# A recommendation tower: weights loaded later, and one table look-up moved from the head into tile 0's step

**Profiler page.** How to read it: one execution, slowest core, us unless ns; L and a number is a source line. 1 busy time by engine, 2 the same in 40 slices (tenths; PEclk the granted TensorE clock), 3 DMA queues, 4 the chain that set the end, 5 groups by cost and what they waited for, 6 DMA issues and landing times.

```text
span 407.0 us, 7529 instructions
## 1 busy us (share of the span) xinstructions
PE 377.5 (93%) x2861; PEld 340.7 (84%) x2861; DVE 288.6 (71%) x581; ACT 205.7 (51%) x409; POOL 283.0 (70%) x299
## 2 busy tenths in 40 slices
PE   2867879898999999999999999999999999999997
PEld 1656769898889888998899988988889889878886
DVE  2984879999786788768986887777887685244210
ACT  3895617273626354463635446363544637555533
POOL 8877777777777777777777777777777777774000
PEclk9996989999999999999999999999999999999999
DMA  7992122424332434225142342324342251443120
GB/s 207 280 270 73 48 54 52 89 68 114 68 75 64 89 89 90 57 70 120 53 87 66 78 106 63 77 67 89 87 93 56 68 121 52 89 91 91 36 45 10
DMA packets 62729, 35.59 MB, mean 87 GB/s; under 512 B 51616, under 2 KB 56441, under 8 KB 62685
## 3 DMA queue, kind: packets, MB, share of 16 engines
q0 software_dynamic: 9280, 19.02, 17.9%
q1 hardware_dynamic: 52694, 15.44, 17.6%
q10 hardware_dynamic: 720, 0.66, 0.6%
HBM read 29.33 MB, written 5.76 MB: 86 GB/s over the span
## 4 chain that ended last, share of the span: by engine, by line
PE 80%; DVE 7%; POOL 5%; issue 3%; ACT 2%; DMA 2%; POOLq 0%; DVEq 0%
PE ring L496 23%; PE table_out L459 14%; PE table_out L460 12%; PE mlp L512 10%; PE mlp L520 7%; PE ring L481 5%; DVE one_hot L714 4%; PE mlp L514 3%; POOL looked_up L414 3%; DVE z L732 3%; PE spread_ids L425 2%; PE mlp L524 2%; POOL rows L414 2%; DMA rows<-in_tbl,idx 2%; ACT ct L596 1%
## 5 line engine op out<-in xcount | busy, mean ns | idle before, releaser
L414 POOL DMA_INDIRECT rows<-in_tbl,idx x272 | 258.9, 952 | 82.9 <-issue 82.0
L714 DVE TENSOR_SCALAR one_hot<-spread_ids,row_no 125x256 fp32r<-125x256 f32 x476 | 190.4, 471 | 2.9 <-PE spread_ids L425 1.5
L459 PE MATMUL table_out<-one_hot,tab_hi 125*128 125x256 f32 x472 | 124.7, 299 | 9.8 <-ACT one_hot L591 4.4
L460 PE MATMUL table_out<-one_hot,tab_lo 125*128 125x256 f32 x472 | 118.3, 286 | 0.0
L732 DVE COPY z<-ring 108x416 f32<-108x416 f32 x64 | 57.9, 904 | 79.1 <-PE ring L496 78.0
L496 PEld LDWEIGHTS ring<-ct 128*108 128x108 f32 x1024 | 105.2, 175 | 9.0 <-issue 4.6
L496 PE MATMUL ring<-ct 128*108 128x104 f32 x1024 | 108.2, 259 | 1.9 <-DVE ct L736 1.0
L459 PEld LDWEIGHTS table_out<-one_hot,tab_hi 125*128 125x128 f32 x472 | 90.8, 192 | 18.5 <-issue 6.1
L460 PEld LDWEIGHTS table_out<-one_hot,tab_lo 125*128 125x128 f32 x472 | 90.9, 193 | 0.0
L601 ACT COPY z<-ring 108x416 f32<-108x416 f32 x64 | 58.3, 910 | 52.0 <-PE ring L496 49.2
L578 ACT COPY looked_up<-table_out 128x256 f32<-128x256 f32 x59 | 22.5, 381 | 72.4 <-PE table_out L460 72.2
(11 more groups left out here) (40 smaller groups left out, 173.6 us busy)
## 6 DMA issues: line engine op xcount, KB each, us to landing
z_dram<-z SPq DMA_DIRECT2D x64, 87.8 KB
rows<-in_tbl,idx POOLq DMA_INDIRECT x272, 2.5
z<-in_tbl SPq DMA_DIRECT2D x9, 448.0 KB
pairs<-z_dram SPq DMA_DIRECT2D x14, 117.0 KB
pairs<-z_dram SPq DMA_DIRECT2D x7, 104.0 KB
w_sb<-in_W_top SPq DMA_DIRECT2D x1, 702.0 KB
dense_t<-in_dense_cols ACTq DMA_DIRECT2D x5, 128.0 KB, 2.3
w_sb<-in_W_top SPq DMA_DIRECT2D x1, 512.0 KB
```

The lines of the kernel that those rows point to most:

```text
L414: pool.indirect_dma_start(gathered_rows(t, f), None, tables[table], bass.IndirectOffsetOnAxis(ap=idx[:, t, table:table + 1], axis=0)).then ...
L459: pe.matmul(table_bank(q), tab_hi[0:CROWS, k, c, :], hot, start=(c == 0), stop=False)
L460: pe.matmul(table_bank(q), tab_lo[0:CROWS, k, c, :], hot, start=False, stop=(c == CHUNKS - 1)).then_inc(one_hot_used, 1)
L714: dve.tensor_scalar(one_hot[:, (q * CHUNKS + c) % OH_BUFS, :], ids_bank(q)[0:CROWS, q % 2, :], row_no[0:CROWS, c:c + 1], None, ALU.is_equa ...
```

**Old kernel.**

| what | before |
|---|---|
| time, median of 3 | 409.76 us (408.56 to 410.62) |
| the profiled execution's own time | 408.84 us |
| its span | 407.0 us |
| TensorE (PE) busy | 377.5 us, 93% |
| VectorE (DVE) busy | 288.6 us, 71% |
| ScalarE (ACT) busy | 205.7 us, 51% |
| GpSimd (POOL) busy | 283.0 us, 70% |
| granted TensorE clock, mean | 0.987 |

**Task.**

```python
e = jnp.stack([tbl_0[ids[:, 0]], ..., tbl_25[ids[:, 25]]], axis=1)   # 2048 x 26 x 128
combined = jnp.concatenate([e, r_dense_x[:, None, :]], axis=1)       # 27 features
interact = jnp.einsum('bfd,bgd->bfg', combined, combined)
z = interact[:, _TRIU_I, _TRIU_J]                                    # 351 pairs
h = jnp.concatenate([z, r_dense_x], axis=1)                          # 479
h = jnp.maximum(h @ W_top1 + b_top1, 0.0)                            # 512
h = jnp.maximum(h @ W_top2 + b_top2, 0.0)                            # 256
y = h @ W_top3
```

**Modification.** Of the eight head look-ups TensorE does seven; the eighth (number 7) comes after tile 0's first products. Its comparisons stay in the head. The later look-ups are spread anew over the gaps. Tile 0's unit 1 is transposed after look-up 5 and not 4, and copied after the comparisons of table 6 and not 5; ScalarE copies unit 2 and the dense columns ahead of its comparisons of table 7. On SyncE's queue the ids of tiles 1 to 15 follow table 5 and not table 1, with one dense block instead of three; the other two and the weights wait until tile 0's transposes are done. ScalarE's wait for the weights moves to tile 2.

```diff
+FIRST_LOOKUPS = HEAD_LOOKUPS - 1
...
-    return min(LOOKUPS, HEAD_LOOKUPS + -(-n * (LOOKUPS - HEAD_LOOKUPS) // gaps))
+    return min(LOOKUPS, FIRST_LOOKUPS + -(-n * (LOOKUPS - FIRST_LOOKUPS) // gaps))
...
                 load_table(sp, k)
-                if k == 1:
+                if k == RAW_BUFS - 1:
                     sp.dma_start(idx[:, 1:TILES, :], ids[:, 1:TILES, :]).then_inc(idx_loaded[1], 16)
-                if k == 4:
-                    for r in range(DENSE_BUFS):
-                        sp.dma_start(dense_t[:, r, :], dense_cols[:, r * BLOCK:(r + 1) * BLOCK]).then_inc(
-                            dense_loaded[r], 16)
+                    load_dense(0)
+
+            sp.wait_ge(ring_filled, UNIT_NO["T", 0, NT - 1] + 1)
+            for r in range(1, DENSE_BUFS):
+                load_dense(r)
...
-            for q in range(HEAD_LOOKUPS):
-                if q == 7:
-                    pe.wait_ge(ids_converted, 2)
+            for q in range(FIRST_LOOKUPS):
                 look_up(q)
                 if q == 2:
                     transposes(0, 0)
-                if q == 4:
+                if q == 5:
                     transposes(0, 1)
-                if q == 6:
-                    transposes(0, 2)
+            transposes(0, 2)
             transposes(0, 3)
+            pe.wait_ge(ids_converted, 2)
...
                     read_table(k - 1)
+                if k == HEAD_LOOKUPS - 1:
+                    read_transposed(0, 2)
+                    place_dense(0).then_inc(placed, 1)
                 compare(k, ACT_CHUNKS[0])
                 compare(k, ACT_CHUNKS[1])
...
-                if k == HEAD_LOOKUPS - 1:
-                    read_transposed(0, 2)
-            place_dense(0).then_inc(placed, 1)
-            read_table(HEAD_LOOKUPS - 1)
             act.wait_ge(lo_made, NO)
-            act.wait_ge(weights_loaded, 16 * 6)
             for t in range(TILES):
                 nxt = t + 1
+                if t == 2:
+                    act.wait_ge(weights_loaded, 16 * 6)
...
-                if k == 5:
+                if k == 6:
                     read_transposed(0, 1)
             dve.wait_ge(lo_made, NO)
             read_transposed(0, 3)
-            for q in gap_lookups(0, 0)[:1]:
-                compare_table(q)
...
                     for q in [*gap_lookups(t, g)[1:], *gap_lookups(t, g + 1)[:1]]:
-                        compare_table(q)
+                        if q >= HEAD_LOOKUPS:
+                            compare_table(q)
```

More of the change, by code:

```diff
@@ L350, in load_pairs, with load_dense @@
                     pairs_loaded[b % 2], 16)
+            def load_dense(r):
+                sp.dma_start(dense_t[:, r, :], dense_cols[:, r * BLOCK:(r + 1) * BLOCK]).then_inc(dense_loaded[r], 16)
             def store_y(b):
```

**Estimate beforehand.** TensorE, nearly always busy from about 100 us, left only head idle to win; of some 4.5 us lead, GpSimd's gather issue would let 0 to 1.5 us stay. Forecast 408.8 us, range 406.0 to 410.9.

**After the run.** The kernel now needs 1.5% more time.

| what | before | after |
|---|---|---|
| time, median | 409.75 us (408.03 to 410.63, 6 runs) | 414.77 us (413.51 to 417.55, 6 runs) |
| ratio, 95% interval | | 1.0146 (1.0117 to 1.0175) |
| the profiled execution's own time / its span | 408.84 / 407.0 us | 416.76 / 414.9 us |
| TensorE busy | 377.5 us | 380.4 us |
| VectorE busy | 288.6 us | 288.4 us |

A forecast was written before the change was run, and what follows sets the result against it.

The forecast's parts named there:

- the head's lead: Tile 0's products begin near 44 us instead of 48.60; TensorE then leads by some 4.5 us for equal work, alone giving 405.
- The emptier queues: Early on, fewer loads ahead of the gathers might let GpSimd issue sooner, adding a little to the gain.
- the loads would free the early gathers: Tile 0's second transposes lose their 2.15 us wait, as 1.7 MB of weights and dense columns no longer precede the gathers.
- the look-up carried through tile 2: One look-up more through tile 2, 2 us of TensorE and more of VectorE, may use up even the 1.5 us lead.
- GpSimd's pace: A gather every 1.25 us leaves slack of 2.6 and 1.5 us at tiles 2 and 3; at most 1.5 us lead passes.
- The way to the other side: Gather waits lower TensorE's clock and the deferred look-up lands where VectorE paces: 2.5 us net loss, 412.3; slower chance 0.10.

**Why the prediction was wrong.**

**The main cause.** The kernel was forecast at 408.8 us, no real change, and took 414.8 beside 409.75 of the kernel before (1.2% more by the medians, 1.46% by the ratio of the record). Some two thirds of the loss come from two even-first pairs of look-ups (an even one and the next odd one in one step of the schedule) that the new spread formula puts into tile 2 and tile 7, where TensorE has no slack: the second look-up begins with a spread of ids (two matmuls that write the ids of the next two look-ups) into the bank that VectorE is still comparing from, and TensorE stands 2.11 and 2.13 us and in the profiled execution then runs at the half clock (1.2 and not 2.4 GHz) for about 3 us each time (from 107 to 110 us the view gives the granted clock as 0.50, the third number from the end):

```profile
107.00:110.00 3.00, 3.00 (x12) 2.73 (x12) 2.05 (x6) 0.37 (x1) 2.39 (x3) 0.50 0.26 66
```

With only those two pairs made odd-first (one look-up each kept back by a step) the changed kernel took 411.36 us, 0.42% over the kernel before instead of 1.46%. That is 3.4 us less between the medians, 4.3 us by the ratios, and 5.3 us between the profiled spans, 4.9 of them in the two stretches with the pairs. With only the new spread put into the kernel before, that one took 416.46 us, 1.98% more; in its profile the pairs hold at most 3.5 of 6.5 us, and waits for gathers with the slower clock behind them the rest, so this run alone doesn't show the pairs' price.

**The step that failed first: the head's lead.** The prediction let tile 0's products begin near 44 and gave TensorE 4.5 us of lead at equal work. The products began 2 us later than that, and then ran slower. The emptier queues were to let GpSimd issue sooner, if anything. GpSimd had more long issues in its first 37 us, and issued tile 0's last gather at 41.62 and not 40.17; TensorE waited 2.90 and 1.04 us for rows, and the products began at 46.10. Windows of the changed kernel show what the prediction left out (length, busy us of TensorE's matmuls, its weight loads, VectorE, ScalarE and GpSimd, each with its count, granted clock, share of the DMA engines, GB/s):

```profile
41.00:46.00 5.00, 2.45 (x10) 1.65 (x10) 2.87 (x5) 2.54 (x4) 3.78 (x5) 0.59 0.15 40
46.00:50.00 4.00, 3.90 (x21) 3.93 (x22) 0.68 (x1) 2.08 (x4) 3.08 (x4) 0.50 0.85 227
50.00:52.00 2.00, 2.00 (x10) 1.71 (x10) 0.22 (x1) 0.26 (x1) 1.39 (x3) 0.50 1.03 294
```

The granted clock is at half from 46 to 52 us, under tile 0's products (3.18 us for 1.74) and the look-up that the change had moved behind them. VectorE is busy 0.90 of the 6 us from 46 to 52: the ids for the next two look-ups are spread inside that moved look-up, so its comparisons start at 52.37 us where they had started at 48.18. The first row is the kernel before, the second the changed one:

```profile
48.18 3.19 DVE L714 TENSOR_SCALAR one_hot<-spread_ids,row_no 125x256 fp32r<-125x256 f32 x8
```

```profile
52.37 6.36 DVE L718 TENSOR_SCALAR one_hot<-spread_ids,row_no 125x256 fp32r<-125x256 f32 x16 [2.16 <-PE spread_ids L431]
```

Waiting was in the prediction; its price in clock stood only in the way to the slower side, and VectorE's later start in neither sum. Of the lead nothing was left: tile 1's first transposes came 1.5 us earlier with a look-up of 2.1 us still owed, so 0.6 us late at equal work. A lead of zero alone would have left the forecast at the old 409.8 us, inside its range. With the new head, three look-ups in tile 0's first step and the rest of the schedule as before, the kernel took 0.6% longer, but an even-first pair stands in that first step, with a wait of 2.63 us that the changed kernel doesn't have. That the loads would free the early gathers was right, and that this alone brings nothing was measured: 409.22 beside 409.36 us.

**The step that was mis-priced: the look-up carried through tile 2.** The prediction gave it 2 us of TensorE and let it use up at most the 1.5 us of lead that passes GpSimd; what it does to the order of the look-ups was put at nothing, and tile 7 did not appear. In its place the runs showed a wait of 2.11 us in tile 2 and one of 2.13 us in tile 7, with the half clock behind both in the profiled execution: the stretch of tile 2 took 28.0 us and 26.0 with the pair odd-first, that of tile 7 29.0 and 26.1. The prediction counted look-ups ("one look-up more through tile 2") and did not list them. The formula with 56 instead of 55 look-ups to spread over 51 steps moves every later step that holds two. Listing them needs only the program, and the kernel before showed the price of an even-first pair: the 3.01 us wait for VectorE in tile 0, which the prediction read as a cost of the head.

**The step that held, but bound little: GpSimd's pace.** It was to take back the lead at tiles 2 and 3. The changed kernel never had that lead, and its transposes came 0.7 us and 5.6 us after the rows' landing (86.35 against 83.16 + 2.5, 112.56 against 104.37 + 2.6). Where a kernel did come early the limit was there, issue and 2.5 us: the kernel before with the new spread waited 2.54 us before 65.75 and 2.74 us before 86.97 for gathers issued 2.5 us earlier, and the kernel with odd-first pairs waited 0.76 us before 106.65 for one issued at 104.14. The limit itself moved, as GpSimd's long issues put tile 2's sixteenth gather at 84.42 in the one and not at 82.39. This step was right about the chance of a gain, and said nothing of a loss: in the kernel before with the new spread the granted clock was 0.59 from 88 to 92 us after the second wait, and at equal work it was 2.9 us behind by tile 3's first transposes.

**The way to the other side** was named as clock falls and a deferred look-up in VectorE's stretch, 2.5 us. Clock and VectorE were indeed the actors, but mostly behind a wait of the program that was not seen, and twice; that the direction of this way was right is in part luck.

**Open.** The rest over the kernel before with the pairs turned, 0.42%, was not split by a run. In that kernel's profile it is 0.7 us behind at equal work at tile 3's first transposes, then come 0.76 and 0.16 us of waits for gathers and one odd-first pair more than before (0.55 us). Where the half clock follows a wait is known for the profiled executions alone; the mean granted clocks of the changed kernel's six executions lie between 0.967 and 0.988, and the one at 0.988, as high as the kernel before in its profile, still took 413.51 us, 3.8 us above the median of the kernel before, so most of the loss stands without the clock.

**What to carry to other kernels.**

When a constant feeds a formula that deals work out over a loop, print the dealt schedule of both versions and compare it step by step: the damage can lie 60 us and 180 us behind the edit. A resource filled for two items at a time has a parity: look for places where both items are used with nothing between them, and shift one item by a step. An engine that arrives early at a transfer it must wait for may pay again afterwards: in its clock, as with 0.59 from 88 to 92 us after the wait of 2.74 us, and in the engines that it feeds, as, in part, with VectorE's start at 52.37 and not 48.18.

**What the runs showed of the hardware.**

The same wait doesn't always bring the slower clock: after the same 2.1 us wait at 229.5 us TensorE's granted clock was 0.50 for more than 2 us in one kernel and 1.00 in another with the same work there, 1.5 us of difference. These are two kernels with one profile each; six executions of the changed kernel alone had mean granted clocks from 0.967 to 0.988. The Trainium skill, page "TensorE: Matmul & The Clock Gate", section "What's actually happening", calls the number of slow matmuls at the start of one kernel run-variable; the spread of those means agrees with a clock that varies from run to run, and no run here shows its place. GpSimd's issue of a gather took 0.94 us as a rule and up to 2.0 us in the head. Some of the long ones stood at about the same times in most kernels (near 9.8, 13.4, 16.9 and 20.4 us), others in other places from kernel to kernel, also in stretches with few loads (1.64 us at 35.93 us in the changed kernel, DMA engines busy 16% from 34 to 38 us). With them tile 2's sixteenth gather came 0.8 us later than before in the changed kernel and 2.0 us later in the kernel before with the new spread. Their cause was not looked for.
